# Attention scores of a windowed transformer: one product for each head in place of a product for each pair of heads

**Profile.** The page is one execution under the profiler, slowest core; times in us unless marked ns, Lnnn a source line. Parts: engine busy times, 40 slices in busy tenths (PEclk is TensorE's granted clock), DMA queues, the critical chain, the costliest instruction groups (busy, mean ns, idle before and its releaser), DMA issues. The chain is left out here.

```text
span 677.2 us, 18865 instructions; the slowest of 8 cores (674.8 to 677.2 us)
## 1 busy us (share of the span) xinstructions
PE 602.0 (89%) x7085; PEld 518.4 (77%) x7085; DVE 524.2 (77%) x1047; ACT 555.2 (82%) x981; POOL 525.6 (78%) x414
## 2 busy tenths in 40 slices
PE   3446899687899999999999999999999999999873
PEld 1334566575688888888888888888888888888763
DVE  5857676444788888888888888888898888888543
ACT  3777778534689999999999989999999999898756
POOL 2134675139999999999999999999999999999500
PEclk9755555567999999999999999999999999999987
DMA  1561351002233333343333533335333342222200
GB/s 51 122 126 35 63 159 69 0 1 64 72 90 99 86 80 79 80 123 94 80 83 82 139 87 80 84 84 141 76 81 86 89 104 71 64 66 67 72 5 21
DMA packets 45675, 53.44 MB, mean 79 GB/s; under 512 B 14576, under 2 KB 25104, under 8 KB 45456
## 3 DMA queue, kind: packets, MB, share of 16 engines
q1 hardware_dynamic: 45584, 52.23, 30.9%
HBM read 18.31 MB, written 0.33 MB: 28 GB/s over the span
## 5 line engine op out<-in xcount | busy, mean ns | idle before, releaser
L1481 POOL TENSOR_TENSOR rotated_k<-normed_k,scaled_tables 128x1024 f32<-128x1024 f32 x30 | 71.2, 2374 | 11.8 <-DVE normed_k L1349 9.5
L1485 POOL TENSOR_TENSOR normed_k<-normed_k,scaled_tables 128x1024 f32<-128x1024 f32 x30 | 73.9, 2463 | 0.1
L1143 ACT ACTIVATE keys_t<-R 64x1024 f32<-64x1024 f32 x60 | 61.1, 1019 | 15.3 <-PE R L922 15.0
L1489 POOL TENSOR_TENSOR rotated_q<-rotated_q,normed_q 128x1024 f32<-128x1024 f32 x30 | 71.4, 2379 | 2.4
L1489 POOL TENSOR_TENSOR rotated_k<-rotated_k,normed_k 128x1024 f32<-128x1024 f32 x30 | 71.9, 2395 | 0.0
L1485 POOL TENSOR_TENSOR normed_q<-normed_q,scaled_tables 128x1024 f32<-128x1024 f32 x30 | 71.8, 2392 | 0.0
L1481 POOL TENSOR_TENSOR rotated_q<-normed_q,scaled_tables 128x1024 f32<-128x1024 f32 x30 | 71.0, 2366 | 0.9 <-DVE normed_q L1343 0.9
L1390 DVE TENSOR_TENSOR attn_out<-R,inv_prob_sum 128x1024 f32<-128x1024 f32 x30 | 36.7, 1224 | 39.9 <-PE R L1000 39.9
L985 PE MATMUL R<-keys_t,queries_t 128*32 128x128 f32 x1920 | 60.3, 279 | 2.3 <-ACT queries_t L1135 1.7
L1014 PEld LDWEIGHTS b<-attn_out_t,wo 128*128 128x128 f32 x480 | 57.9, 191 | 3.4 <-issue 1.0
L1000 PE MATMUL R<-window_values,probs_t 128*32 128x128 f32 x1920 | 58.6, 274 | 0.7 <-ACT probs_t L1165 0.7
(11 more groups left out here) (278 smaller groups left out, 1786.0 us busy)
## 6 DMA issues: line engine op xcount, KB each, us to landing
window_values<-values_raw SPq DMA_DIRECT2D x480, 64.0 KB, 2.0
wqkv<-in_Wqkv SPq DMA_DIRECT2D x36, 256.0 KB, 3.1
wo<-in_Wo SPq DMA_DIRECT2D x6, 512.0 KB, 5.5
w<-in_W SPq DMA_DIRECT2D x1, 2304.0 KB, 12.3
window_values<-keys_t SPq DMA_DIRECT2D x4, 512.0 KB, 9.0
w<-in_W SPq DMA_DIRECT2D x6, 192.0 KB, 5.1
X<-in_hidden SPq DMA_DIRECT2D x2, 256.0 KB, 3.4
tab<-in_rotary SPq DMA_DIRECT2D x1, 320.0 KB, 4.1
```

What stands on the lines that cost most here:

```text
L1143: ins = act.activation(keys_t[rows, :, head, o:o + P], by_pair(KEYS_TURNED[rows, :]), ACT.Copy)
L1481: pool.tensor_tensor(Q4(rotated[:, :]), swapped(normed[:, :]), table(i % 2, c + 1), ALU.mult).then_inc(s[x + "_sin"], 1)
L1485: pool.tensor_tensor(Q4(normed[:, :]), Q4(normed[:, :]), table(i % 2, c), ALU.mult).then_inc(s[x + "_cos"], 1)
L1489: pool.tensor_tensor(rotated[:, :], rotated[:, :], normed[:, :], ALU.add).then_inc(s[x + "_rotated"], 1)
```

**Old kernel.**

| | before |
|---|---|
| median of the timed runs | 679.65 us |
| lowest, highest | 679.02, 695.02 us |
| the profiled execution: its time | 679.02 us |
| the profiled execution: its span | 677.2 us |
| span of the 8 cores | 674.8 to 677.2 us |
| TensorE matmul busy | 602.0 us (89%) |
| TensorE weight load busy | 518.4 us (77%) |
| VectorE busy | 524.2 us (77%) |
| ScalarE busy | 555.2 us (82%) |
| GpSimd busy | 525.6 us (78%) |

**Reference program.**

```python
bk2, bv2 = (look(bk), look(bv))                          # 32 keys before + 32 own
sim = jnp.einsum('bhwie,bhwje->bhwij', bq, bk2) * QK_SCALE
sim = jnp.where(mask, -jnp.finfo(sim.dtype).max, sim)
attn = jax.nn.softmax(sim, -1)
out = jnp.einsum('bhwij,bhwje->bhwie', attn, bv2)
```

**Modification.** Each product of a pair becomes two products of 64 rows: even heads read rows 0 to 63 of the queries and keys, odd heads rows 64 to 127. The output holds 64 columns per product. Even heads go to the first half of the score region and odd heads to the second, each half one PSUM bank, so the order of heads in the scores is by parity; the subtraction of the maxima writes the probabilities back in the order by pair. The mask and the maxima run over the same region as before. The zero blocks are still cleared but no longer read by the scores.

```diff
+        by_parity = lambda x: x.rearrange("p (a c k) -> p a c k", a=2, c=PAIRS)
...
                 for p in range(PAIRS):
-                    for b in range(WPT):
-                        w = slice(b * WIN, (b + 1) * WIN)
-                        o = i % 2 * P + b * WIN
-                        mm = pe.matmul(SCORES[w, p * P:(p + 1) * P], queries_t[:, p, w], keys_t[:, p, :, o:o + K2], start=True, stop=True)
+                    for head, rows in enumerate((slice(0, DH), slice(DH, P))):
+                        for b in range(WPT):
+                            w = slice(b * WIN, (b + 1) * WIN)
+                            o = i % 2 * P + b * WIN
+                            mm = pe.matmul(by_parity(SCORES)[w, head, p, :], queries_t[rows, p, w], keys_t[rows, p, head, o:o + K2], start=True, stop=True)
                 mm.then_inc(s["scores_made"], 1)
...
-                dve.tensor_tensor(probs[:, :, :, :].rearrange("p c a k -> p (c a) k"), by_head(SCORES[:, :]),
-                                  row_max[:, :].unsqueeze(2).to_broadcast([P, HEADS, K2]), ALU.subtract).then_inc(s["maxima_subtracted"], 1)
+                dve.tensor_tensor(probs[:, :, :, :].rearrange("p c a k -> p a c k"), by_parity(SCORES[:, :]),
+                                  row_max[:, :].rearrange("p (a c) -> p a c", a=2).unsqueeze(3).to_broadcast([P, 2, PAIRS, K2]), ALU.subtract).then_inc(s["maxima_subtracted"], 1)
```

**Outcome.** Run time went up by 3.0%.

The changed kernel took 704.12 us (median of 4 executions, 696.05 to 707.73), the kernel before 679.34 us. The ratio is 1.030, with a 95% interval of 1.025 to 1.035: slower. In three of the four executions, the profiled one of 707.73 us among them, one pair of cores (0 and 1, or 2 and 3) had a mean granted clock of about 0.85 where the others had 0.88 to 0.89, so what follows is read on core 4 of the profiled one, whose clock was 0.891; the execution without such a pair, 696.05 us, is 1.025 times the time before.

What follows compares the result with a forecast made beforehand. The prediction took TensorE to bound the stream: scores 1.71 us longer over 30 tiles, 51 us, less some 6 us in the first tiles, gave about 725 us, with 8 chances in 10 between 670 and 738 us.

Steps and rivals of the forecast that it cites:

- TensorE sets the pace in the stream: Stream of tiles: TensorE, busy 258.70 of 260 us, was claimed to have no slack, only 1.3 us in 260.
- Loads of 32 columns follow one another at 27 ns, whatever their rows: Scores on TensorE: each weight load was estimated to cost about 27 ns, so the shorter stream gains nothing.
- the slope of the durations: TensorE weight loads: 191 ns for 128 columns against 112 ns for 32, hence about 27 ns per 32 columns.
- The factor I wrote for the shorter stream: Scores on TensorE: halved columns and paired row halves would allow 128/64/2 of the old spacing, said to gain nothing.
- So the scores take 1.71 us longer in each of 30 tiles, 51 us: Scores on TensorE: 64 x 26.7 ns = 1.71 us more per tile, 51 us over 30 tiles.
- The other side: Scores overlap and fall to about 1 us, GpSimd sets the end: some 15 us gained, 665 us; faster by over 2%: 0.14.

**Why the prediction was wrong in its size, and right in its direction for another reason.**

**What decided the outcome.** The change doubles the instructions of the scores, and the program of TensorE arrives in blocks of 256 instructions. Seven to ten times on each core a block is used up in 1.3 to 5.0 us, before the next one is there, and TensorE stands still for 0.5 to 2.6 us. On core 4 these gaps make 15.8 us, and twice it then works on at half clock for 3.4 us. In the kernel before the shortest block lasts 6.24 us, and there is no such gap. The proof is a pair of kernels that differ only in how many tiny products stand at the start of the program, and so in where the block ends fall within the scores: 672.33 us with the ends early in the scores and no gap, 714.54 us with them late and 17 gaps of over 1 us on the slowest core. (Both leave out the same half of the attention products.) With the program of the changed kernel moved on by 64 instructions, its gaps moved one tile ahead, again to where blocks of 256 end.

The account on an undisturbed core, from the 3rd to the 30th tile's scores: 441.8 us before, 454.7 us after, 12.9 us more. The nine of the 27 steps that hold a gap grew by 16.2 us together, and their gaps are 15.8 us; my estimate for the two stretches at half clock is about 1.4 us each, by the six projection passes that took 2.7 us where 1.5 is usual, and the shorter scores take some of it back. The other 18 steps became 3.3 us shorter together, 0.18 us each (16.38 to 16.20 us), though the scores themselves became 0.2 to 0.4 us shorter.

**TensorE sets the pace in the stream.** Right for the kernel before and for the gaps: it was busy 258.7 of 260 us, and each gap of over 1 us lengthened its step by about its own length or more (20.2 in place of 16.1 us for a gap of 2.5 us and the half clock after it). But it holds only down to a step of 16.05 us: with half of the attention products left out on top of the shorter scores, and no gaps, most steps stayed at 16.05 us, though TensorE was still busy for 256.72 of 260 us. A high busy share alone did not show who sets the pace.

**Loads of 32 columns follow one another at 27 ns, whatever their rows.** This step failed, and it was the only cost in the sum. I took the slope of the durations, 79 ns for 96 columns, as the time that a load keeps the loading path to itself. Durations of overlapping instructions do not say that. With every product reading all 128 rows but still one head each, 128 loads and passes took 1.99 us, 14.0 ns apiece; with 64 rows, 1.58 to 1.78 us. The spacing before, 26.7 ns, was that of the stream: 128 columns over four column groups, which is 13.3 ns for 64. I had this reading too, since the streamed columns were halved, and set it aside without a row that could tell the two apart: both gave about 27 ns in the kernel before (79 ns / 96 x 32 is 26.3). The factor I wrote for the shorter stream, 128/64/2, comes to 1 and was a slip; by half the columns the spacing halves.

On this point the Trainium skill, page "TensorE: Matmul & The Clock Gate", section "Part 3: Packing small matmuls — row/col tiling", says that tiles of the array run concurrently, with starts about 4 ns apart. The trace agrees as to concurrency: with the row halves a load and pass together took 10.9 ns, (1.60 - 0.22) / 127, less than the 13.3 ns of the stream above. It does not come down to 4 ns; the least on any core was about 10 ns.

**So the scores take 1.71 us longer in each of 30 tiles, 51 us.** In place of it they became 0.2 to 0.4 us shorter in most tiles, and 1.5 to 2.5 us longer in five, where TensorE waited for its program. The forecast of 725 us, 45 us up, stands against 704.12 us, 25 us up by the medians and 20 us by the ratio of 1.030. That the kernel became slower at all, as forecast, was luck: the cost that I had put into the sum was absent, and the one that came, the delivery of instructions, was not in it.

**The other side: eight tiles run together, the scores fall to 1 us, and GpSimd sets the end at 665 us.** The mechanism was half there. The scores fell to about 1.6 us, the quickest steps without a gap to 16.06 us, and the kernel without gaps, which has only half of the attention products, took 672.33 us with GpSimd busy for 97% of the stream's middle. That GpSimd is what holds the step there is argued from this share and not shown. I left out that an instruction stream this dense must also be delivered; the doubled count stood in the prediction, but only as loads and passes.

The Trainium skill, page "Runtime: NRT & Kernel Launch", section "Instruction fetch mechanics", says that instructions are refilled in blocks of 16 KiB, 256 of them, and the traces agree: packets of 16,384 bytes and gaps at multiples of 256. The same section gives TensorE's store 128 KiB, speaks of two lines of 16 KiB further on, and calls the crossing into a new block mostly hidden. Here the engine resumed 1.2 to 1.6 us after the end of the fetch begun in the very block before it, as if it held two blocks, and the crossing cost up to 2.6 us. The measurement decides.

**What to carry to other kernels.**

Splitting a product into smaller ones that run side by side multiplies instructions, and they have a price of their own: count how long 256 instructions of the engine last in the densest stretch, and compare it with the time that a block of program takes to come, here 3.7 to 7.0 us from the start of the block before, at the gaps of core 4. In this kernel, idle time put down to "issue" inside one loop, at the same few instructions on most cores and at multiples of 256 in the program's order, was this cost; it moved when instructions were added far ahead of it. When a slope of durations and a rate of starts both explain a spacing, find a row in which they differ before one of them carries a sum.

**What the runs showed that I had not expected.**

- Where block ends fall moved the same work by 42.2 us (672.33 and 714.54 us), through 29 tiny products at the very start of the program.
- With a gap of 2.51 us the granted clock was 1.00 in the gap's first 2 us and 0.50 when the work went on, for 3.4 us in all. The gap of 2.37 us had such a stretch too, and the other seven on core 4 (0.72 to 2.28 us) had none.
- At the gaps of core 4 the fetch of a block, 0.9 to 1.5 us long, began 1.2 to 4.1 us after the block before it had been entered. For the gaps in the 18th and the 22nd tile's scores it is this late start, 4.0 to 4.1 us, that makes the gap, as those blocks ran for 4.4 and 3.9 us. What delays it wasn't found; other transfers on the same engines are a guess that no run here tests.
